# Early-fusion transformer block with routed experts: the router's products, two copies and the threshold search are rearranged

### What is the reference?

```python
def reference(x, txt, ...):
    # 64 images of 3x224x224 in 16x16 patches -> 196 tokens, plus 32 text tokens: 228 tokens of width 256
    h = silu(patches @ tok_W1 + b1) @ tok_W2 + b2
    h = concatenate([h, txt], axis=1)
    h = h + attn(layernorm(h))
    h = h + ffn(layernorm(h))

def attn(x):                                   # 16 heads of 16
    xn = rms_norm(x, ln1_w)
    q, k = normalize(xn @ Wq), normalize(xn @ Wk)
    a = softmax(where(causal, (q @ k.T + rel_bias) * scale, -1e6))
    y = (a @ v) @ Wo + x
    return relu(rms_norm(y, ln2_w) @ W1) @ W2 + y      # hidden 1024

def ffn(x):                                    # 8 experts, N = 64*228 rows
    scores = softmax(x @ Wr)
    G, idx = top_k(scores.T, ceil(N * 2 / 8))          # each expert takes its 3648 best rows
    X_e = gelu(x[idx] @ W1[e] + b1[e]) @ W2[e] + b2[e]
    return zeros.at[idx].add(G * X_e)
```

### What was edited?

In the loop over pairs:

- TensorE's order after the second token product becomes: turn the attention's rows (yT), turn the router's rows (x2T), output projection (wo), router's products of tiles 0 and 1, turn its sum (y2T), router's products of tiles 2 and 3, hidden layer. It was x2T, yT, all router's products, wo, y2T, hidden layer. ScalarE copies yT ahead of x2T, and VectorE takes the router's products out after it has made the low part of y2.
- The second turned block of queries and keys (qkT 1) is copied by ScalarE ahead of its exponentials; it was copied by VectorE ahead of its masks.
- The rows turned early (yq 0 and 1) are normalised by VectorE ahead of masks 10 and 11; it did it behind them. Two of the patch products move one and two slots on.

In the search a round settles two bits: VectorE counts against three candidates, TensorE sums three columns, and VectorE counts how many of the three reach CAP. There are 15 rounds.

```diff
-        for m, steps in ((0, {7: 1, 9: 1, 11: 1, 13: 1, 15: 1, 16: 1}), (1, {22: 1, 24: 1, 26: 1, 27: 1, 29: 1, 30: 1})):
+        for m, steps in ((0, {7: 1, 9: 1, 11: 1, 13: 1, 16: 1, 18: 1}), (1, {22: 1, 24: 1, 26: 1, 27: 1, 29: 1, 30: 1})):
...
-        def pe_logits(j):
-
-            wait_standing(pe, x2_copied, KC * (j + 2))
-            for t in range(NT):
+        def pe_logits(j, tiles=range(4)):
+
+            if tiles[0] == 0:
+                wait_standing(pe, x2_copied, KC * (j + 2))
+            for t in tiles:
...
-            last.then_inc(router_made, 1)
+            if tiles[-1] == NT - 1:
+                last.then_inc(router_made, 1)
...
                 pe_tok2(part, i, 1)
+                pe_yT(part, i - 1)
                 pe_x2T(i - 2)
-                pe_yT(part, i - 1)
-                pe_logits(i - 2)
                 pe_wo(part, i - 1)
+                pe_logits(i - 2, range(2))
                 pe_y2T(part, i - 1)
+                pe_logits(i - 2, range(2, NT))
...
-            with eng.Fori(0, 30) as k:
+            with eng.Fori(0, ROUNDS) as k:
                 pe.wait_ge(counts_ready, k + 1)
-                pe.matmul(Y[1][:, 0:1], group_ones[:, :], cnt[:, 0:1], start=True, stop=True).then_inc(counts_summed, 1)
+                pe.matmul(Y[1][:, 0:3], group_ones[:, :], cnt[:, 0:3], start=True, stop=True).then_inc(counts_summed, 1)
...
             def exps(part, j):
                 first = part.kind == "first"
-                qkT_evacuate(part, 0)
+                for k in range(2):
+                    qkT_evacuate(part, k)
...
             def iteration(part, i):
+                yT_evacuate(part)
                 x2_transposed(i - 2)
-                yT_evacuate(part)
...
                 first = part.kind == "first"
-                qkT_evacuate(part, 1)
                 for g in range(NG):
                     pair = g % (H // 2)
+                    if g in (10, 11):
+                        normalise_early(part, g - 10)
                     dve.wait_ge(exp_done, NG * j + (g + 1))
...
-                    if g in (10, 11):
-                        normalise_early(part, g - 10)
...
                 tail(part, i - 1)
-                router_out(i - 2)
                 front_xs(i, range(2))
                 y2_low(part, i - 1)
+                router_out(i - 2)
...
-            with eng.Fori(0, 30) as k:
-                chain.enter(k, 4)
-                step(dve.tensor_tensor(cand[:, :], thr[:, :], biti[:, :], ALU.bitwise_or))
-                dve.tensor_scalar(hit[:, :], scoreT[:, :], cand[:, :].bitcast(F32), None, ALU.is_ge, ALU.add,
-                                  accum_out=cnt[:, 0:1]).then_inc(counts_ready, 1)
-                step(dve.tensor_scalar(biti[:, :], bitv[:, :], 0.5, None, ALU.mult))
+            with eng.Fori(0, ROUNDS) as k:
+                chain.enter(k, 6)
+                step(dve.tensor_tensor(cand[:, :], thr[:, :].to_broadcast([128, 3]), biti[:, :], ALU.bitwise_or))
+                junks = (hit, above, equal)
+                for c in range(3):
+                    last = dve.tensor_scalar(junks[c][:, :], scoreT[:, :], cand[:, c:c + 1].bitcast(F32), None, ALU.is_ge, ALU.add,
+                                             accum_out=cnt[:, c:c + 1])
+                last.then_inc(counts_ready, 1)
+                step(dve.tensor_scalar(biti[:, :], bitv[:, :], 0.25, None, ALU.mult))
                 dve.wait_ge(counts_summed, k + 1)
-                step(dve.tensor_scalar(kept[:, :], Y[1][:, 0:1], float(CAP), bitv[:, 0:1], ALU.is_ge, ALU.mult))
-                dve.tensor_scalar(bitv[:, :], bitv[:, :], 0.5, None, ALU.mult)
+                step(dve.tensor_scalar(passed[:, :], Y[1][:, 0:3], float(CAP), None, ALU.is_ge, ALU.add,
+                                       accum_out=passes[:, 0:1]))
+                step(dve.tensor_scalar(kept[:, :], passes[:, :], bitv[:, 0:1], None, ALU.mult))
                 step(dve.tensor_tensor(thr[:, :], thr[:, :], kept[:, :], ALU.bitwise_or))
-            chain.leave(30)
+                step(dve.tensor_scalar(bitv[:, :], bitv[:, :], 0.25, None, ALU.mult))
+            chain.leave(ROUNDS)
```

More of the change, by code:

```diff
@@ L93, in early_fusion_kernel @@
     SAFE = 75.0
+    ROUNDS = 15
     assert CAP == GROUPS * W and T <= 128 and LASTP > 0 and NTILES == R * GT and SLOTC == 32
@@ L219, in early_fusion_kernel @@
         rank = s2("rank", [128, SEG])
-        bitv = s2("bitv", [128, 1])
-        biti = s2("biti", [128, 1], I32)
-        cand = s2("cand", [128, 1], I32)
+        bitv = s2("bitv", [128, 3])
+        biti = s2("biti", [128, 3], I32)
+        cand = s2("cand", [128, 3], I32)
+        passed = s2("passed", [128, 3])
+        passes = s2("passes", [128, 1])
         kept = s2("kept", [128, 1], I32)
         thr = s2("thr", [128, 1], I32)
-        cnt = s2("cnt", [128, 4])
+        cnt = s2("cnt", [128, 6])
         need = s2("need", [128, 2])
@@ L909, in _ @@
                       start=True, stop=True).then_inc(norms_summed, 1)
-            pe.wait_ge(counts_ready, 31)
-            pe.matmul(Y[1][:, 1:2], group_ones[:, :], cnt[:, 1:2], start=True, stop=True)
-            pe.matmul(Y[1][:, 2:3], earlier_ones[:, :], cnt[:, 2:3], start=True, stop=True).then_inc(offs_summed, 1)
+            pe.wait_ge(counts_ready, ROUNDS + 1)
+            pe.matmul(Y[1][:, 3:4], group_ones[:, :], cnt[:, 3:4], start=True, stop=True)
+            pe.matmul(Y[1][:, 4:5], earlier_ones[:, :], cnt[:, 4:5], start=True, stop=True).then_inc(offs_summed, 1)
             pe.wait_ge(offs_ready, 1)
-            pe.matmul(Y[1][:, 3:4], earlier_ones[:, :], cnt[:, 3:4], start=True, stop=True).then_inc(offs_summed, 1)
+            pe.matmul(Y[1][:, 5:6], earlier_ones[:, :], cnt[:, 5:6], start=True, stop=True).then_inc(offs_summed, 1)
             pe.wait_ge(pos_ready, 1)
@@ L1619, in _ @@
                               ALU.subtract).then_inc(shifted, 1)
-            dve.memset(bitv[:, :], float(1 << 29))
+            for k in range(3):
+                dve.memset(bitv[:, k:k + 1], float((k + 1) << 28))
             dve.wait_ge(expert_biases_in, 16 * (NE + KC))
@@ L1655, in _ @@
                 step(dve.tensor_tensor(thr[:, :], thr[:, :], kept[:, :], ALU.bitwise_or))
-            chain.leave(30)
+                step(dve.tensor_scalar(bitv[:, :], bitv[:, :], 0.25, None, ALU.mult))
+            chain.leave(ROUNDS)
             tf = thr[:, :].bitcast(F32)
-            dve.tensor_scalar(above[:, :], scoreT[:, :], tf, None, ALU.is_gt, ALU.add, accum_out=cnt[:, 1:2])
+            dve.tensor_scalar(above[:, :], scoreT[:, :], tf, None, ALU.is_gt, ALU.add, accum_out=cnt[:, 3:4])
@@ L1660, in _ @@
             dve.tensor_scalar(equal[:, :], scoreT[:, :], tf, None, ALU.is_equal, ALU.add,
-                              accum_out=cnt[:, 2:3]).then_inc(counts_ready, 1)
-            dve.wait_ge(counts_ready, 31)
+                              accum_out=cnt[:, 4:5]).then_inc(counts_ready, 1)
+            dve.wait_ge(counts_ready, ROUNDS + 1)
             step(dve.tensor_tensor_scan(rank[:, :], equal[:, :], equal[:, :], 0.0, ALU.add, ALU.max))
             dve.wait_ge(offs_summed, 1)
-            step(dve.tensor_scalar(need[:, 0:1], Y[1][:, 1:2], -1.0, float(CAP), ALU.mult, ALU.add))
@@ L1666, in _ @@
-            step(dve.tensor_tensor(need[:, 1:2], need[:, 0:1], Y[1][:, 2:3], ALU.subtract))
+            step(dve.tensor_scalar(need[:, 0:1], Y[1][:, 3:4], -1.0, float(CAP), ALU.mult, ALU.add))
+            step(dve.tensor_tensor(need[:, 1:2], need[:, 0:1], Y[1][:, 4:5], ALU.subtract))
             step(dve.scalar_tensor_tensor(hit[:, :], rank[:, :], need[:, 1:2], equal[:, :], ALU.is_le, ALU.mult))
             dve.scalar_tensor_tensor(above[:, :], above[:, :], 0.0, hit[:, :], ALU.add, ALU.add,
-                                     accum_out=cnt[:, 3:4]).then_inc(offs_ready, 1)
+                                     accum_out=cnt[:, 5:6]).then_inc(offs_ready, 1)
@@ L1672, in _ @@
             dve.wait_ge(offs_summed, 2)
-            step(dve.scalar_tensor_tensor(rank[:, :], rank[:, :], Y[1][:, 3:4], above[:, :], ALU.add, ALU.mult))
+            step(dve.scalar_tensor_tensor(rank[:, :], rank[:, :], Y[1][:, 5:6], above[:, :], ALU.add, ALU.mult))
             dve.tensor_scalar(rank[:, :], rank[:, :], -1.0, None, ALU.add).then_inc(pos_ready, 1)
```

### What did one profiled run look like?

The page is one execution under the profiler, slowest core; times in us unless marked ns, Lnnn a source line. Parts: engine busy times, 40 slices in busy tenths (PEclk is TensorE's granted clock), DMA queues, the critical chain, the costliest instruction groups (busy, mean ns, idle before and its releaser), DMA issues. The chain is left out here.

```text
span 3990.9 us, 83863 instructions
## 1 busy us (share of the span) xinstructions
PE 3583.6 (90%) x28702; PEld 2316.2 (58%) x28702; DVE 2658.5 (67%) x5608; ACT 2093.4 (52%) x3456; POOL 1759.7 (44%) x1395
## 2 busy tenths in 40 slices
PE   2799999999999999999999992499999999999997
PEld 1466666666666666666666662355555555555554
DVE  3677777777777777777777765755555555554554
ACT  1555555555555555555555543265656656565664
POOL 1234233342333423334233320166667666666766
PEclk9799999999999999999999995599999999999999
DMA  7322323223232232322323107223233332323233
GB/s 136 54 40 45 53 50 52 39 45 53 50 52 40 45 53 50 53 39 45 53 50 53 27 15 190 71 39 65 45 66 58 53 68 45 66 45 66 46 46 45
DMA packets 297487, 219.80 MB, mean 55 GB/s; under 512 B 107846, under 2 KB 284680, under 8 KB 297208
## 3 DMA queue, kind: packets, MB, share of 16 engines
q1 hardware_dynamic: 188562, 155.40, 20.3%
q0 software_dynamic: 107264, 62.29, 10.2%
q10 hardware_dynamic: 1496, 0.01, 0.0%
HBM read 115.76 MB, written 62.74 MB: 45 GB/s over the span
## 5 line engine op out<-in xcount | busy, mean ns | idle before, releaser
L1744 DVE SCALAR_TENSOR_TENSOR hTs<-hTe,scales,hTs 128x456 f16<-128x456 f32 x514 | 322.7, 689 | 447.1 <-ACT hTs L1224 447.1
L1528 DVE TENSOR_TENSOR pr<-pr,bias_t 114x684 f32<-114x684 f32 x512 | 484.0, 966 | 127.9 <-ACT pr L1083 127.9
L1920 POOL DMA_INDIRECT out_dram<-contrib,idx_cur x256 | 525.7, 2053 | 98.4 <-issue 76.8
L1083 ACT ACTIVATE pr<-SC 114x684 f32<-114x684 f32 x512 | 375.4, 748 | 186.4 <-PE SC L480 182.3
L952 PE MATMUL SC<-xgT,ws 128*128 128x456 f16 x2316 | 468.8, 357 | 0.0
L1913 POOL DMA_INDIRECT xg<-xn_rows,idx_cur x264 | 407.5, 1544 | 117.4 <-issue 61.1
L399 PE MATMUL G<-img,w1t 128*128 128x392 f32 x768 | 349.3, 546 | 73.2 <-DMA img<-turned 56.7
L1864 POOL CAST qkp<-qkraw 114x256 f16<-114x256 f32 x128 | 89.3, 722 | 727.1 <-DVE qkraw L1460 727.1
L952 PEld LDWEIGHTS SC<-xgT,ws 128*128 128x128 f16 x2316 | 227.3, 98 | 220.9 <-issue 3.3
L541 PE MATMUL SC<-yT,w1m 128*128 128x456 f16 x1536 | 323.0, 357 | 18.5 <-ACT yT L1119 11.2
L1224 ACT ACTIVATE hTs<-hTe,scales 128x456 f16<-128x456 f32 x514 | 330.7, 670 | 0.0
(11 more groups left out here) (274 smaller groups left out, 7270.0 us busy)
## 6 DMA issues: line engine op xcount, KB each, us to landing
raw<-in_x_dram SPq DMA_DIRECT2D x192, 196.0 KB, 6.3
img<-turned SPq DMA_DIRECT2D x384, 98.0 KB, 2.8
we<-in_L_ffn_W_dram SPq DMA_DIRECT2D x34, 1024.0 KB, 7.7
out_dram<-stage SPq DMA_DIRECT2D x32, 456.0 KB
xn_rows<-stage SPq DMA_DIRECT2D x32, 456.0 KB
xg<-xn_rows,idx_cur POOLq DMA_INDIRECT x264, 3.9
out_dram<-contrib,idx_cur POOLq DMA_INDIRECT x256, 5.5
bias_by_distance<-pr SPq DMA_DIRECT2D x1, 2429.6 KB, 29.7
```

Source lines behind the costliest of these rows:

```text
L1083: act.activation(pr[g % 4][:, :, :], SC[g % 2][0:T, :, 0:QW], ACT.Exp).then_inc(exp_done, 1)
L1528: dve.tensor_tensor(pr[g % 4][:, :, :], pr[g % 4][:, :, :], bias_t[:, 2 * pair:2 * pair + 2, :], ALU.mult).then_inc(probs_done, 1)
L1744: dve.scalar_tensor_tensor(hTs[:, 1, m, :], hTe[:, m, :], scale_at(scales, 2, e), hTs[:, 0, m, :], ALU.mult, ALU.subtract).then_inc(h_spli ...
L1920: pool.indirect_dma_start(out=out_rows, out_offset=bass.IndirectOffsetOnAxis(ap=idx_cur[k4][:, t:t + 1], axis=0), in_=contrib[k][:, t, :], ...
```

### What were the times without the change?

| | PE | PEld | DVE | ACT | POOL | granted clock |
|---|---|---|---|---|---|---|
| whole span, busy us | 3583.6 (90%) | 2316.2 (58%) | 2658.5 (67%) | 2093.4 (52%) | 1759.7 (44%) | 0.966 |
| 200 to 2300 us (pairs), busy us | 1979.23 | 1379.03 | 1604.17 | 1112.06 | 748.15 | 1.00 |
| 2460 to 2500 us (search), busy us | 8.20 | 7.00 | 25.16 | 24.03 | 0.00 | 0.50 |
| 2500 to 3980 us (lists, experts), busy us | 1390.84 | 783.67 | 827.79 | 836.17 | 948.78 | 0.97 |

### Did it help?

New time over old: 0.9896, so faster.

The changed kernel takes 3950.27 us (median of 4 runs, 3945.83 to 3964.91) against 3992.15 us before (median of 4, 3988.9 to 3994.95): a ratio of 0.9896, 95% interval 0.9876 to 0.9916. The profiled execution took 3950.07 us, its span is 3948.3 us at the same granted clock, 0.966.

The account below looks back on a forecast made before the run. TensorE was taken to bound the stage of the pairs. Terms of 0.8, 0.4 and 0.3 us made 1.5 us a pair, 46 us over 31, plus 3 us from the search: 3941 us predicted, range 3912 to 3973.

Parts of the forecast that it names:

- The bound: Stage of the pairs: TensorE busy 94% of 2100 us, nearly every wait paid in full, about 4 us a pair winnable.
- the copy: Third head pair's scores: ScalarE copying block 1 as soon as it is turned closes TensorE's 0.9 us wait; counted 0.8 us.
- ScalarE's first exponential: Start of the attention: ScalarE's copy holds it back a little, but TensorE has other products there; no separate size.
- The early normalising: Second early turn: normalising ahead of the mask closes a 0.8 us wait; counted 0.4 us, part being given back.
- GpSimd's image copy: End of the attention: a mask runs beside this copy, so part of the early normalising's win is given back.
- The router's products: Turn of y2: they fill its 0.8 us wait and that for the high part, opening an evacuation wait; counted 0.3 us.
- The search: Bit search: 15 new rounds take 84 us instead of 87 us for 30, 3 us less.
- A new round: Search: it adds two counts of 1.1 us and two to three small steps of 0.2 us, about 5.6 us.

### Why was the prediction right in sum, and where its terms missed?

**What made the kernel faster.** Mainly one thing: the second turned block of queries and keys is copied by ScalarE instead of VectorE. With that alone the kernel took 3968.7 us, where the kernel before took 3999.1 on the same chip (ratio 0.9935, interval 0.9918 to 0.9952; it is not exactly the quotient of the two medians), and a pair of images fell from 71.14 to 70.33 us. The whole change makes a pair 70.14 us long, 1.00 us less, and four fifths of that are this copy. The bit search gives 5.8 us more, once.

**The bound.** The forecast held that TensorE is the bound of the stage of the pairs, with 94% of its time busy, so that its own waits are paid in full and nothing else is worth much. That was right for the copy: TensorE stood 0.9 us a pair ahead of the third pair of heads' scores, because the copy sat in VectorE's list behind a chain of roots; 0.8 us was forecast and 0.81 measured. The place before the change:

```profile
1276.77 0.62 DVE L1474 COPY qkT<-G 128x912 f16<-128x912 f16 x1
...
1277.52 0.31 PE L479 MATMUL SC<-qkT 64*114 64x228 f16 x2 [0.90 <-DVE qkT L1474]
```

and with the copy alone changed, where the same scores start with no wait:

```profile
1253.82 0.92 ACT L1043 COPY qkT<-G 128x912 f16<-128x912 f16 x1 [0.80 <-PE G L464]
...
1256.26 0.31 PE L479 MATMUL SC<-qkT 64*114 64x228 f16 x2
```

ScalarE's first exponential did come 0.4 us later, as the forecast said it would, and TensorE had other products in that time; the first products of probabilities start 0.8 us earlier in the pair.

**The early normalising was forecast at 0.4 us a pair and gives 0.19.** This step failed in size, and for another reason than the one it gave. Alone on the kernel before it made a pair 70.95 us long. The wait of 0.8 us that was aimed at is gone, but one of the patch products that was moved along had been filling the time in which ScalarE copies block 6 of the turned queries and keys; with it gone, TensorE waits 0.72 us for that copy. The forecast looked only at the wait that closes. It expected instead that GpSimd's image copy at the end of the pair would take part of the win back. That limit is real, but just out of sight in the changed kernel, where the last mask ends 0.13 us before TensorE starts the last products of probabilities and TensorE doesn't wait for it: with the products put back in their old slots and the normalising left early, TensorE has neither of the two waits and yet a pair takes 70.36 us, because it now waits 0.9 us for the last masks, which end 0.73 us behind GpSimd's copy. With that copy cut to an eighth as well, a pair takes 69.48 us. So the moved slots were worth having: they are 0.22 us better than the old ones as long as the copy stands where it does. With the old slots the early normalising would be worth nothing: the other two parts alone (0.81 and 0.04 us) would make a pair about 70.29 us long, an estimate from the single runs, and with it added it took 70.36.

**The router's products were forecast at 0.3 us a pair and give 0.04.** This step failed. The forecast set the idle time ahead of y2's turn (0.8 us) against a new wait for the token blocks' evacuation (it is 0.85 us in the trace of the changed kernel) and counted 0.3 us as won with the filler products put in the two waits. TensorE does start y2's turn about 0.55 us earlier in its pair: 13.17 us after the pair's last products of probabilities before, 12.62 after. But 3 us later, when the hidden layer's products resume behind the low part of y2, it is 16.07 against 16.10 us (16.04 with the new order alone). The lines before:

```profile
1304.75 0.58 PE L497 MATMUL Y<-pr,v 114*17 114x228 f32 x8
...
1316.83 2.58 POOL L1831 TENSOR_TENSOR stage<-yn,h_copy 114x512 f32<-114x512 f32 x2
...
1317.88 1.68 DVE L1408 TENSOR_SCALAR xs<-h,mv,lt 114x256 f32<-114x256 f32 x2
...
1317.92 1.00 PE L388 MATMUL G<-ident,yn 114*128 114x114 f32 x8 [0.78 <-DVE yn L1518]
...
1320.82 2.68 PE L541 MATMUL SC<-yT,w1m 128*128 128x456 f16 x13 [0.23 <-DVE yT L1430]
```

and the first and the last of them in the changed kernel:

```profile
1281.17 0.58 PE L500 MATMUL Y<-pr,v 114*17 114x228 f32 x8
...
1297.27 2.68 PE L544 MATMUL SC<-yT,w1m 128*128 128x456 f16 x13 [0.23 <-DVE yT L1437]
```

In between stands a chain that the forecast didn't follow: VectorE makes the low part of y2 behind two operations on xs, and these end 0.15 us after GpSimd's two additions end, before and after alike; and GpSimd's additions start at a time set by the statistics of the token blocks, which the change doesn't touch (12.08 us after the same landmark before, 12.14 after). Cutting the additions to 8 of 256 columns brought the two operations from 2.36 to 0.73 us and a pair from 70.14 to 69.33 us. That shows that TensorE's wait ahead of the hidden layer comes from the additions, and that they cost more than the whole router part could win. It isn't shown that the new order would give its 0.3 us without them, since the old order was not run with short additions; the traces only show that the hidden layer's first product starts 0.38 us earlier in its pair with the new order (14.13 against 14.51 us in most pairs).

**VectorE and GpSimd.** Both limits have one form: the VectorE operation, started while GpSimd's copy or addition runs, ends a fixed time after it. The xs operations ended 0.15 us after the additions. A mask of 0.87 us took 2.45 us (before), 2.46 (after) and 3.17 (old slots), and each time ended 0.73 to 0.74 us after GpSimd's copy ended. The Trainium skill, "SBUF — State Buffer", section "SBUF: two separate sides", says that GpSimd shares a pair of ports with VectorE operations that have two inputs in SBUF (against a GpSimd operation that reads SBUF) or run in a 2-port mode, and that one operation holds the pair for its whole length while the other blocks. For the copy and the additions the traces agree: the delay follows the end of GpSimd's operation and is not a share of its length. The other direction can be read too: between 200 and 2300 us GpSimd's copy takes 2.84 to 2.89 us when it starts outside a mask, and 3.41 (before), 3.02 (after) and 3.55 us (old slots) when it starts 0.18, 0.57 and 0.03 us into one, and in all three kernels it ends 2.70 to 2.73 us after that mask. So the two hold each other back by turns. Where the rule and the traces part, the traces count: masks that started inside one of GpSimd's four normalising operations, which also read and write SBUF, took at most 0.87 us before and 0.95 us after, even with over 0.6 us of the operation to run, so they were hardly held. The normalising itself took 6.78, 7.00 and 7.68 us; four masks a pair started inside it before and after, five with the old slots.

**The search was forecast at 3 us less and gives 5.8.** The direction and the mechanism held: it is VectorE's chain, two bits cost two more counts and save one whole passage over TensorE and back. A new round was put at 5.6 us and measures 5.41: the counts follow each other by 1.08 us, not 1.1, and the rest of what a round adds, its new small operations, comes to 0.35 us (5.41 less 2.90 less two times 1.08), not 0.4 to 0.6. Over 15 rounds this small error is the 3 us, since the saving is a difference of two large numbers, 86.9 and 81.1 us. The sum of squares of the expert weights stayed off the path: TensorE made its product for it 0.4 us behind the last round's, with no wait.

**The sum.** 1.5 us a pair was forecast and 1.00 measured, which is 29 us over 29 pairs; the stage gave 35.7 us against 46 forecast; the search gave more than forecast, and the medians differ by 41.9 us (3992.15 and 3950.27) where the forecast's terms came to 49. Nearly 7 us of the measured difference are not in the length of the ordinary pairs: 3 us are two pairs of 72.65 us that the profile of the kernel before has (the profile with the copy alone has one, the others none), and the rest lies in the first and last pairs, above all in the second filling distance (88.66 us before, 83.40 after, 83.83 with the copy alone). No term of the forecast had these, nor the 2.8 us more from the search, so that the total came as near as it did, 3950 us against 3941, is in part luck. What makes these long pairs was not looked into.

### What carries over to other kernels?

When the bound engine's list is reordered, follow each filler both ways: the place where it goes and the place it leaves, since a product that is moved into one gap may have been covering another. A gap that is closed is only worth what is left at the next place where the engine meets a chain that did not move, so read the offset of several landmarks in one loop body, before and after, and see where the two come together again. Where a VectorE operation of the kinds seen here (two inputs in SBUF, or a float32 TENSOR_SCALAR from SBUF) falls on a large copy or addition of GpSimd, count it as ending behind GpSimd's, and the other way round when VectorE was first; and put small copies that free a waiting TensorE on whichever engine has an empty list at that moment.

### What did the runs show of the hardware?

- A 114x256 float32 TENSOR_SCALAR of VectorE takes 0.40 us away from GpSimd's 114x512 additions and up to 1.36 us, rarely 1.49, when it starts in one of them; a 114x684 mask takes 0.87 us and up to 3.18 us beside a 96x1568 copy. A 128x456 SCALAR_TENSOR_TENSOR of VectorE that reads one input from PSUM took 0.63 us both beside that copy and away from it.
- Three accumulating counts of 128x912 in a row follow each other by 1.08 us, although each is shown as 1.16 us, and each has a read of the accumulator of 0.08 us. Most small dependent VectorE operations of the search's rounds follow each other by 0.19 to 0.25 us, whatever their one to three columns.
- Taking a sum over three columns instead of one made no difference to TensorE's part of a round: 0.58 to 0.59 us in both.
- A pair's length repeats to within 0.05 us in nearly all of 29 pairs, while whole runs of one kernel spread over 6 to 20 us. So gains of 0.04 and 0.19 us a pair can be told apart from one trace each, where the ratios of whole runs (0.9982 and 0.9978, with intervals that overlap) can't.
